# Two fused layers on eight cores: GpSimd, VectorE and the load queue put into another order

### What does this kernel compute?

```python
xn = layernorm(x)
x = x + L0_attn(xn) + L0_ffn(xn)     # layer 0, from the same xn
xn = layernorm(x)
x = x + L1_attn(xn) + L1_ffn(xn)     # layer 1, from the same xn

L0_attn: conv of 3 taps 512 -> 3*128, q/k/v to 16 heads of 64, causal softmax in blocks of 128,
         wo, proj_w, proj_b
L0_ffn:  xf @ W_base.T + b_base, plus the two best of 8 adapters of rank 16
L1_attn: q, k, v = xn @ w.T + b; softmax over the 32 heads of one token (scores are 32x32 per token)
L1_ffn:  w_gu = scales[g_idx] * (nibbles - (zeros[g_idx] + 1)); h = silu(gate) * up;
         w_d the same way; h @ w_d           # 512 -> 2*1376 -> 512
```

### Which lines change?

- The load queue: `pk` is loaded behind the last part of `w_rest` rather than ahead of its fourth part; `x1`, the two bias rows and `dpk` are issued behind the three loads of `w1` rather than ahead of them.
- GpSimd: the zeroing of `kh` comes to it from VectorE, ahead of the first reciprocal root. The two bias rows and the residual are added in steps 4 and 5 of the attention rather than ahead of step 0. Nine of the eleven gathers of `d` are issued behind step 7, and two at the start of layer 1, where all eleven were; the zeroing of `vb` takes their place between the parts of q and k.
- VectorE: the first of the four `gu` tiles is no longer made ahead of the attention; nibbles come in step 1, tiles 0 to 2 in steps 2 to 7, and tile 3 in layer 1 in the place of the zeroing of `vb`.
- The second norm goes block by block, and the first half of the output no longer waits for the second.
- Tiles of the stage are placed anew to allow it. The four gathers of `gu` stay right behind `index_ready`.

```diff
-    S_PREPARED = {0: 1, 3: 2, 6: 3}
-    S_SCALED = {1: (1, 0), 2: (1, 1), 4: (2, 0), 5: (2, 1), 7: (3, 0), 8: (3, 1)}
+    S_NIBBLES = 1
+    S_PREPARED = {2: 0, 4: 1, 6: 2}
+    S_SCALED = {2: (0, 0), 3: (0, 1), 4: (1, 0), 5: (1, 1), 6: (2, 0), 7: (2, 1)}
+    S_RESIDUAL = 4
...
         for n in range(3):
             rest(n)
-        sp.dma_start(pk[:].rearrange("p k c -> p (k c)"), gu_packed_in).then_inc(packed_in, 16)
         rest(3)
         rest(4)
         rest(5)
         rest(6)
-        sp.dma_start(brow[:], ...proj_b...).then_inc(brow_in, 16)
-        sp.dma_start(brow2[:], ...base_b...).then_inc(brow_in, 16)
-        sp.dma_start(x1[:], ...).then_inc(res_in, 16)
-        sp.dma_start(dpk[:]..., d_packed_in).then_inc(keep["dpk_in"], 16)
-
+        sp.dma_start(pk[:].rearrange("p k c -> p (k c)"), gu_packed_in).then_inc(packed_in, 16)
         sp.wait_ge(conv_full, 3)
         for n in range(3):
             c = slice(n * KD * D, (n + 1) * KD * D)
             sp.dma_start(w1[:, c], w1_in[:, c]).then_inc(w1_loaded[n], 16)
+        sp.dma_start(x1[:], ...).then_inc(res_in, 16)
+        sp.dma_start(brow[:], ...proj_b...).then_inc(brow_in, 16)
+        sp.dma_start(brow2[:], ...base_b...).then_inc(brow_in, 16)
+        sp.dma_start(dpk[:]..., d_packed_in).then_inc(keep["dpk_in"], 16)
...
         pool.wait_ge(mhalf_set, 1)
+        for half in range(2):
+            pool.memset(kh[half * DH0:(half + 1) * DH0, :, 1 - half, :], 0.0).then_inc(kh_zeroed, 1)
+            pool.wait_ge(kh_zeroed, half + 1)
         pool.wait_ge(ve_ready, 1)
         pool.tensor_tensor(rstd[:], veps[:], mhalf[:], ALU.pow).then_inc(rstd_ready, 1)
         pool.wait_ge(index_ready, 1)
         for k in range(KD):
             gather(k)
-        pool.wait_ge(brow_in, 32)
-        pool.tensor_tensor(brow[:], brow[:], brow2[:], ALU.add).then_inc(brow_ready, 1)
-        pool.wait_ge(brow_ready, 1)
-        pool.wait_ge(res_in, 16)
-        for t in range(NT):
-            pool.tensor_tensor(x1[:, t, :], x1[:, t, :], brow[:], ALU.add).then_inc(res_ready, 1)
         for s in range(STEPS):
             pool.wait_ge(rsum_ready, s + 1)
             pv = prob[:, s % 3, :].rearrange("p (h k) -> p h k", h=HG)
             pool.tensor_tensor(pv, pv, spread(rsum[:, s % 3, :], P), ALU.mult).then_inc(prob_ready, 1)
+            if s == S_RESIDUAL:
+                pool.wait_ge(brow_in, 32)
+                pool.tensor_tensor(brow[:], brow[:], brow2[:], ALU.add).then_inc(brow_ready, 1)
+                pool.wait_ge(brow_ready, 1)
+                pool.wait_ge(res_in, 16)
+            if S_RESIDUAL <= s < S_RESIDUAL + NT:
+                t = s - S_RESIDUAL
+                pool.tensor_tensor(x1[:, t, :], x1[:, t, :], brow[:], ALU.add).then_inc(res_ready, 1)
+
+        pool.wait_ge(v_full, NHG)
+        for n in range(D_FIRST):                       # 5
+            pool.indirect_dma_start(keep["d"][:, n, :], ...)
+        pool.wait_ge(base_read, 1)
+        for n in range(D_FIRST, D_SECOND):             # up to 9
+            pool.indirect_dma_start(keep["d"][:, n, :], ...)
...
-        for half in range(2):
-            dve.memset(kh[half * DH0:(half + 1) * DH0, :, 1 - half, :], 0.0).then_inc(kh_zeroed, 1)
         norm()
...
         indices()
-        gu_nibbles()
-        gu_prepared(0)
-        gu_scaled(0, 0)
-        gu_scaled(0, 1)
         dve.wait_ge(const_in, 16 * N_CONST)
...
+            if s == S_NIBBLES:
+                gu_nibbles()
             if s in S_PREPARED:
-                gu_prepared(S_PREPARED[s])
+                gu_turned(dve, S_PREPARED[s])
+                gu_split(dve, S_PREPARED[s])
+                gu_summed(dve, S_PREPARED[s])
...
         for u in range(NQK):              # GpSimd, layer 1
             last_qk(u)
-            if u + N_EARLY < FT:
-                gather(u + N_EARLY)
+            g = slice(u % NQ * (NG // NQ), (u % NQ + 1) * (NG // NQ))
+            pool.memset(vb[:, u // NQ, g]..., 0).then_inc(s_["zeroed1"], 1)
...
+        k = KD - 1                        # VectorE, layer 1
+        between = {1: ((turned, (k,)), (split, (k,))), 2: ((summed, (k,)),), 3: ((scaled, (k, 0)),), 5: ((scaled, (k, 1)),)}
         for u in range(NQK):
             rest(u)
-            vb_zero(u)
+            for f, a in between.get(u, ()):
+                f(dve, *a)
...
         for t in range(NT):
-            dve.wait_ge(s_["down_done"], FT)
+            dve.wait_ge(s_["down_done"], FT + t)
```

More of the change, by code:

```diff
@@ L61 @@
 STAGE = 92 * 1024
+KEYS_AT = 32768 + 4096 + 4096 + 16384
 QPARTS = (0, 0, 0, 1, 1, 2)
@@ L148, in layer0 @@
 def layer0(nc, ctx, at, ps, x, w_conv_in, w_rest_in, bias_f, proj_b, base_b, ident, ident_bf, causal, iota8,
-           w1_in, gu_packed_in, d_packed_in, gu_table, index_in, keep):
+           w1_in, gu_packed_in, d_packed_in, gu_table, d_table, index_in, keep):
     x1, idf, w_conv, xin, w1, gu, idx, w1_loaded, w, dpk, sh, bf = (keep[n] for n in "x1 idf w_conv xin w1 gu idx w1_loaded w_rest dpk sh bf".split())
@@ L154, in layer0 @@
     sb = at.small
-    pk = at("pk", [P, KD, GU_COLS // 4], U32, at.stage)
-    zt = at("zt", [P, 2, GU_COLS // 4], U32, at.stage + 4 * KD * GU_COLS // 4)
-    xT, conv, kh, prob, probT, qh, vh, o, a, har, hT, brow, brow2, neg = at.row(at.stage + 6 * 4 * GU_COLS // 4, (
+    pk, zt = at.row(at.stage + KEYS_AT, (("pk", [P, KD, GU_COLS // 4], U32), ("zt", [P, 2, GU_COLS // 4], U32)))
+    xT, conv, kh, prob, probT, qh, vh, a, har, hT, brow = at.row(at.stage, (
         ("xT", [P, KD, LC], F32), ("conv", [P, 3, L], F32), ("kh", [P, NPAIR, 2, L], F32), ("prob", [P, 3, HG * P], F32),
-        ("probT", [P, 2, HG * P], F32), ("qh", [P, NPAIR, L], F32), ("vh", [P, NBLK, H0 * DH0], F32), ("o", [P, NPAIR, L], F32), ("a", [P, L], F32),
-        ("har", [P, NT, AR], F32), ("hT", [P, L], F32), ("brow", [P, D], F32), ("brow2", [P, D], F32),
-        ("neg", [P, HG * P], BF16)))
+        ("probT", [P, 2, HG * P], F32), ("qh", [P, NPAIR, L], F32), ("vh", [P, NBLK, H0 * DH0], F32), ("a", [P, L], F32),
+        ("har", [P, NT, AR], F32), ("hT", [P, L], F32), ("brow", [P, D], F32)))
+    o, brow2, neg = at.row(at.stage + KEYS_AT + 6 * GU_COLS, (("o", [P, NPAIR, L], F32), ("brow2", [P, D], F32), ("neg", [P, HG * P], BF16)))
     idb = sb("idb", [P, P], BF16)
@@ L198, in layer0 @@
         sem(n) for n in "index_chain index_ready gu_nib gu_z_turned gu_z_split gu_sum".split())
-    gu_made = keep["gu_made"]
+    gu_made, base_read = keep["gu_made"], sem("base_read")
     st_done, ve_ready, rstd_ready, xn_ready = sem("st_done"), sem("ve_ready"), sem("rstd_ready"), sem("xn_ready")
@@ L218, in layer0, with gu_turned, gu_split, gu_summed @@
     I_STEPS = 4
-    S_PREPARED = {0: 1, 3: 2, 6: 3}
-    S_SCALED = {1: (1, 0), 2: (1, 1), 4: (2, 0), 5: (2, 1), 7: (3, 0), 8: (3, 1)}
+    S_NIBBLES = 1
+    S_PREPARED = {2: 0, 4: 1, 6: 2}
+    S_SCALED = {2: (0, 0), 3: (0, 1), 4: (1, 0), 5: (1, 1), 6: (2, 0), 7: (2, 1)}
+    S_RESIDUAL = 4
+    D_FIRST = 4 * R_AR // (4 * D_ROW)
+    D_SECOND = 4 * R_WO // (4 * D_ROW)
     AHEAD = 2
     gi, shift_gu, low, ones = sh[:, 0:N_INDEX], *(sh[:, n:n + 1].bitcast(U32) for n in (C_SHIFT, C_LOW, C_ONES))
+    def gu_turned(dve, k):
+        z = gu[:, k, GU_COLS:GU_ROW].bitcast(U32)
+        dve.wait_ge(gu_in[k], 16)
+        dve.tensor_scalar(z, z, ones, None, ALU.bitwise_xor).then_inc(gu_z_turned, 1)
+    def gu_split(dve, k):
+        zv = gu[:, k, GU_COLS:GU_ROW].bitcast(U32).rearrange("p (b n) -> p b n", b=2 * FT)
+        halves = zt[:, k % 2, :].rearrange("p (b h n) -> p b h n", b=2 * FT, h=2)
+        dve.wait_ge(gu_z_turned, k + 1)
+        if k >= 2:
+            dve.wait_ge(gu_sum, k - 1)
+        dve.tensor_scalar(halves[:, :, 0, :], zv, low, None, ALU.bitwise_and).then_inc(gu_z_split, 1)
+        dve.tensor_scalar(halves[:, :, 1, :], zv, 4, low, ALU.logical_shift_right, ALU.bitwise_and).then_inc(gu_z_split, 1)
+    def gu_summed(dve, k):
+        dve.wait_ge(gu_nib, k + 1)
+        dve.wait_ge(gu_z_split, 2 * k + 2)
+        v = pk[:, k, :].bitcast(U16)
+        dve.tensor_tensor(v, v, zt[:, k % 2, :].bitcast(U16), ALU.add).then_inc(gu_sum, 1)
+    def gu_scaled(dve, k, half):
+        c = slice(half * GU_COLS // 2, (half + 1) * GU_COLS // 2)
+        dve.wait_ge(gu_sum, k + 1)
+        v = gu[:, k, c]
+        dve.scalar_tensor_tensor(v, pk[:, k, :].bitcast(U8)[:, c], 16.0, v, ALU.subtract, ALU.mult).then_inc(gu_made, 1)
+    keep["gu_steps"] = (gu_turned, gu_split, gu_summed, gu_scaled)
     def mm_bank(use, hg=0):
@@ L267, in on_sync @@
             sp.dma_start(w1[:, c], w1_in[:, c]).then_inc(w1_loaded[n], 16)
+        sp.dma_start(x1[:], x[1:1 + L, :].rearrange("(t p) d -> p t d", p=P)).then_inc(res_in, 16)
+        sp.dma_start(brow[:], bass.AP(proj_b.tensor, 0, [[0, P], [1, D]])).then_inc(brow_in, 16)
+        sp.dma_start(brow2[:], bass.AP(base_b.tensor, 0, [[0, P], [1, D]])).then_inc(brow_in, 16)
```

(72 more changed lines are left out.)

### What did one profiled run look like?

One profiled execution on the slowest core, in us unless ns is written; L12 is line 12 of the kernel. 1 busy time (PEld: TensorE's weight loads), 2 busy tenths in 40 slices (PEclk: granted clock), 3 DMA queues, 4 the chain that ended last, 5 costly groups with the idle time before them and its releaser, 6 DMA issues.

```text
span 214.4 us, 2966 instructions; the slowest of 8 cores (210.2 to 214.4 us)
## 1 busy us (share of the span) xinstructions
PE 169.0 (79%) x1162; PEld 126.0 (59%) x1162; DVE 121.3 (57%) x216; ACT 55.5 (26%) x149; POOL 52.7 (25%) x53
## 2 busy tenths in 40 slices
PE   0099993799206998978199999739799999999992
PEld 0068881776105755653188856527677779787740
DVE  6730039347704799981637863299357696471512
ACT  2010022035610243522024425660010244220000
POOL 0106000000055112320437984600003063311200
PEclk9999999589855899999859999988999999999999
DMA  6999999999895000000064898959300000000002
GB/s 138 266 301 345 316 337 319 341 328 249 276 330 209 24 0 0 0 0 0 0 168 51 188 238 178 246 134 222 69 3 3 0 0 3 3 3 0 0 0 98
DMA packets 10080, 28.87 MB, mean 135 GB/s; under 512 B 1554, under 2 KB 4882, under 8 KB 8916
## 3 DMA queue, kind: packets, MB, share of 16 engines
q1 hardware_dynamic: 8612, 18.97, 30.8%
q0 software_dynamic: 1456, 9.73, 16.5%
HBM read 26.60 MB, written 2.10 MB: 134 GB/s over the span
## 4 chain that ended last, share of the span: by engine, by line
PE 39%; DMA 29%; SPq 12%; DVE 6%; issue 6%; POOL 5%; ACT 1%; DVEq 1%; POOLq 0%
DMA brow<-base_b 22%; PE ps L1143 11%; PE ps L1150 9%; SPq L799 5%; DMA qk_dram<-qk 3%; DMA kb<-qk_dram 3%; PE ps L1084 3%; PE ps L1103 2%; PE ps L1118 2%; SPq L250 2%; PE ps L628 2%; PE ps L650 2%; PE ps L674 1%; PE ps L641 1%; SPq L791 1%
## 5 line engine op out<-in xcount | busy, mean ns | idle before, releaser
L1143 PE MATMUL ps<-xT,gu 128*128 128x256 f32 x176 | 41.5, 391 | 5.2 <-DVE h L1031 5.2
L1143 PEld LDWEIGHTS ps<-xT,gu 128*128 128x128 f32 x176 | 34.5, 197 | 14.3 <-DVE h L1031 6.0
L1150 PE MATMUL ps<-d,h 128*128 128x512 f32 x44 | 20.6, 601 | 0.0
L315 ACT ACTIVATE prob<-ps,nmx 128x128 f32<-128x128 f32 x32 | 11.3, 366 | 28.5 <-DVE nmx L486 28.5
L566 PE MATMUL ps<-xT,w_conv 128*128 128x256 f32 x72 | 17.2, 403 | 0.0
L1084 PE MATMUL ps<-xT,w 128*128 128x256 f32 x64 | 16.0, 416 | 0.0
L566 PEld LDWEIGHTS ps<-xT,w_conv 128*128 128x128 f32 x72 | 14.5, 204 | 2.3
L1026 DVE SCALAR_TENSOR_TENSOR gs<-th,ps 128x256 f32<-128x256 f32 x11 | 4.6, 417 | 18.9 <-ACT th L905 18.9
L1084 PEld LDWEIGHTS ps<-xT,w 128*128 128x128 f32 x64 | 13.6, 214 | 2.2
L650 PE MATMUL ps<-idf,prob 128*128 128x128 f32 x32 | 5.6, 304 | 11.7 <-POOL prob L290 11.7
L418 DVE SCALAR_TENSOR_TENSOR gu<-pk,gu 128x1408 f32<-128x1408 uint8 x8 | 13.8, 1739 | 0.2
(11 more groups left out here) (136 smaller groups left out, 304.7 us busy)
## 6 DMA issues: line engine op xcount, KB each, us to landing
w<-w_in SPq DMA_DIRECT2D x3, 1024.0 KB, 35.6
w_rest<-w_rest_in SPq DMA_DIRECT2D x5, 512.0 KB, 25.6
w_conv<-w_conv_in SPq DMA_DIRECT2D x4, 576.0 KB, 8.5
qk_dram<-qk SPq DMA_DIRECT2D x8, 192.0 KB, 7.4
qb<-qk_dram SPq DMA_DIRECT2D x6, 256.0 KB, 9.0
kb<-qk_dram SPq DMA_DIRECT2D x6, 256.0 KB, 6.3
pk<-gu_packed_in SPq DMA_DIRECT2D x1, 1408.0 KB, 20.3
w_rest<-w_rest_in SPq DMA_DIRECT2D x1, 1024.0 KB, 34.2
```

What stands on the lines that cost most here:

```text
L315: e = act.activation(prob[:, s % 3, h * P:(h + 1) * P], ps[:, SC + s % 2, h * P:(h + 1) * P], ACT.Exp, bias=nmx[:, s % 3, h:h + 1], scale= ...
L1143: last = pe.matmul(ps[:, MM + m % 2, up * L:(up + 1) * L], gu_tile(m, k, up), xT[:, k, :], start=(k == 0), stop=(k == KD - 1))
L1150: last = pe.matmul(ps[:, ACC + t, :], h[:, n % NH, t * P:(t + 1) * P], d[:, n, 0:D], start=(n == 0), stop=(n == FT - 1), skip_group_check= ...
```

### How long did it take before?

| | before |
|---|---|
| median of 3 executions | 217.2 us (216.68 to 218.11) |
| profiled execution, its own time | 216.22 us |
| its span, slowest core (core 5) | 214.4 us |
| spans of the eight cores | 210.2 to 214.4 us |
| TensorE matmul busy | 169.0 us (79%) |
| VectorE busy | 121.3 us (57%) |
| ScalarE busy | 55.5 us (26%) |
| GpSimd busy | 52.7 us (25%) |
| largest entries of the chain that ended last | DMA `brow<-base_b` 22%, TensorE L1143 11%, TensorE L1150 9%, queue L799 5% |

### What was expected?

Layer 0 was taken as bounded by GpSimd's wait for the second bias row, `scores` in layer 1 by the path through DRAM. Gains 8 + 1 + 1 - 0.5, about 9.5 us, gave 207.7 us, range 203 to 213.

### Faster or slower?

The kernel now needs 1.7% more time.

| | before | after |
|---|---|---|
| median | 216.96 us (216.68 to 218.11, 4 executions) | 221.03 us (219.97 to 221.51, 4 executions) |
| ratio, 95% interval | | 1.0171 [1.0118, 1.0224] |
| span of the slowest core, profiled | 214.4 us (core 5) | 219.3 us (core 3) |
| mean span of the eight cores, profiled | 212.3 us | 216.1 us |

The change makes the kernel 1.7% slower (1.2 to 2.2%). The first lines of the page after (core 3): busy time of the engines, then the span in 40 slices of 5.48 us, each digit a busy share in tenths.

A forecast was written before the change was run, and what follows sets the result against it.

The forecast's parts named there:

- a gain of 8 us in layer 0: Layer 0: removing GpSimd's wait for the second bias row before its first multiplication should gain about 8 us.
- 1.5 in layer 1: Layer 1: norm by blocks and early first output 1 us, earlier gathers of `d` 1 us, zeroings on GpSimd minus 0.5.
- a start 11 us earlier: Layer 0 attention: with `pk` at about 52 us and nibbles done at about 54, first transposes come some 11 us earlier.
- about 4 us more VectorE work: Attention steps 2 to 10: tiles 0 to 2 instead of most of 1 to 3 add about 4 us on VectorE.
- The nibbles' load at about 52 us: Step 1: VectorE waits for `pk`, expected at about 52 us from the bias row formerly in its queue place.
- GpSimd waiting 1 to 2 us for the bias rows in step 4: Attention step 4: GpSimd may wait 1 to 2 us for the bias rows, now almost last in the queue.
- the 1 us that I counted: Layer 1, ahead of `scores`: earlier gathers of `d` give 1 us through less traffic beside the deciding path through DRAM.
- The slower case I named: Zeroings twice VectorE's time on GpSimd, bias rows holding step 5 until about 75 us: 220 us; slower by over 1% 0.06.

### Why was the prediction wrong?

I forecast 207.7 us, from a gain of 8 us in layer 0 and 1.5 in layer 1; the kernel took 221.03. In the profiled executions, averaged over the cores, layer 0 lost 7.2 us and layer 1 gained 3.4.

**Main cause.** Layer 0's attention steps are bounded by VectorE once GpSimd's wait is gone, and the change made them 11.0 us longer, while their start came only 4.9 us earlier. From the first to the last copy of turned probabilities they went from 27.9 to 38.9 us. With VectorE's work on the first three quantised tiles cut to a few columns, and nothing else changed, the steps took 27.8 us and the kernel 210.5 us, so VectorE sets their length. What the change added there, three other runs show. With VectorE's old order (nibbles and the first tile ahead of the attention) and the nibbles' load early again, the steps took 32.1 us and the kernel 216.4 us; with that load early alone, 38.6 us and 216.7 and 217.2 us in two executions. So VectorE's order is worth 6.5 of the 11.0 us. The residual additions of GpSimd inside the steps are worth 4.2: moved alone into the kernel before, they took the steps from 27.9 to 32.2 us, but brought the start forward by 7.3, and that kernel took 214.7 us, 1.1% less than before.

The late load of the nibbles is the second part, and taken back by itself it gives more of the net time: with it early alone the mean span of the cores fell from 216.1 to 212.9 us, close to the 212.3 of before, and the first addition of layer 1's input came at 104.1 instead of 107.0 us. VectorE's old order on top of that gave 2.5 us more, because it shortens the steps by 6.5 us but delays their start by 4.2 (63.7 against 59.5). So the load put back alone brings back the old time, and both put back give little more; the order was not put back without the load.

**The step that failed: a start 11 us earlier, set against "about 4 us more VectorE work" in the steps.** The start came 4.9 us earlier (below), and the steps grew by 11.0 us. The 4 us were about right for what they name: the tile work between the first and the last copy rose from 13.2 to 16.5 us. But I took it for the whole price, and put two other terms at nothing.

- The residual, moved beside busy steps, slows VectorE, by 3.1 us: groups of small two-input operations went from 0.18 and 0.26 us to 1.22 each while GpSimd added, a third from 0.94 to 2.01, together 1.38 us to 4.46. The Trainium skill, GPSIMD Engine Reference, Key points, says that GpSimd shares its SBUF interfaces with VectorE and that they contend when VectorE reads two inputs from SBUF or runs in a two-port mode. The trace agrees on the two-input operations; the price is the trace's.
- VectorE waits 4.3 us more. 1.2 us are for a result of ScalarE that it used to get during GpSimd's wait. The rest is for TensorE in front of the last copy, where before the last scaling of the fourth tile (2.1 us) filled the time.

I should have laid VectorE's whole timeline against the wait that was to go. GpSimd could have multiplied at 53.4 us and did at 65.0, but of the time to the first copy at 67.2 VectorE idled only 9.4 us; from 30.4 to 37.9 us it had made the nibbles and tile 0, and between 50.2 and 55.9 the preparation and first half of tile 1, while others waited. With the residual moved alone, which takes GpSimd's wait away and leaves VectorE's order, the first copy came 7.3 us earlier. And my own terms do not add up to the gain of 8 us: 11 less 4, less 1 to 2 for a wait in step 4, is 5 to 6.

**The nibbles' load at about 52 us.** It landed at 57.5 us on average (55.8 to 59.4 by core). I took the time of the first bias row, which had stood in its place in the queue; that row landed at 53.3 us (issued at 13.0, 40.3 us to landing), so 52 was too early by the rows as well. Why the load came some 4 us behind that the traces do not settle. Of the 11 us by which I had the first transposes come earlier, 4.9 were left. Putting the load early brings the start forward by only 2.3 us: the attention then waits for the fourth part of the layer's weights (until 42.3 us on the slowest core), and the first copy comes at 59.5 instead of 61.8 us.

**GpSimd waiting 1 to 2 us for the bias rows in step 4.** It did not wait: they landed at about 71 us on the slowest core, and GpSimd came to step 4 at 80.

**Layer 1: 1.5 us.** It gave 3.4. The direction was right, with the zeroing at 0.95 us on GpSimd, about VectorE's 0.91. With the gathers of `d` and the zeroing put back, layer 1 took 55.8 us to `scores` instead of 49.1, so their move was worth more than the 1 us that I counted, at least with the fourth tile made in layer 1. But `kb` no longer decides: its loads are issued from 142.7 to 145.8 us and take 5.7 us, `scores` begins at 159.4, and TensorE waits for VectorE instead, whose preparation of `d` slowed as well (the split of zeros took 1.62 and 1.75 us, against 0.62 and 0.60 before) with GpSimd beside it.

**The slower case I named** (slow zeroings and bias rows at 75 us) gave 220 us, near the measured time, by a way that did not happen: a zeroing took 0.95 us and the bias rows landed at about 71. That it came near is luck.

**Left open.** The tail from the last copy of the attention to the first addition to layer 1's input is 5.2 us on all cores before, and 9.5 and 8.1 us on cores 1 and 3 after: ScalarE starts its last activation 3.1 and 1.9 us behind TensorE with no releaser in the profile, while the gathers of `d` run. With the tile work cut it is 10.7 and 9.6 us on the same two cores; with the gathers back in layer 1, 6.3 and 5.8; with the gathers in place, the nibbles' load early and VectorE's order undone, 5.2 on all. So the gathers alone do not make it, and what does was not settled. On the slowest core it is up to 3 us; without it core 4, at 217.6 us, would have ended last in the profiled execution, 1.7 us below core 3.

### What carries over to other kernels?

A long wait in front of a pipeline is worth at most the idle time of the engine that will bound the pipeline without it: read that engine's timeline through the wait, here 9.4 us of VectorE, where GpSimd had stood still for 40.7 (7.3 us were gained by taking that wait away alone). The price of work moved into busy steps, on the bounding engine or on one beside it, is more than its own time: here 3.2 us of tile work came with 3.1 us of slower operations beside GpSimd and 4.3 us of waits. Of two loads that stand in one queue ahead of the same stage, putting one first moves the wait to the other.

### What did the runs show of the hardware?

- Additions of 128x512 on GpSimd (1.3 us) hold up the smallest two-input operations of VectorE: 128x16 elements went from 0.18 to 1.22 us. Operations with one tensor input are held up too: one of 128x704 words went from 0.62 to 1.62 us in layer 1, beside a GpSimd operation of 1.56 us.
- In the steps after the change TensorE waited 2.67 and 2.80 us for GpSimd's multiplication, and its granted clock averaged 0.82, between its levels of 1.2 and 2.4 GHz; its 132 recorded matmuls took 28.86 us. With VectorE's old order and the early load the clock there was 1.00, the higher level, and 138 took 24.08 us.
